# Adapters loaded once, the activation table at the head, key/value weights alternating with the context, and one order list for all steps behind the weight loop

## The chip, the cores and the metric

The kernel runs on the 8 cores of one Trainium2 chip, each core on 2 of the 16 batch elements with all weights; no core talks to another. The metric is the device time of the slowest core in microseconds (us). PE is TensorE (matmuls), ACT ScalarE, DVE VectorE, POOL GpSimd; SP (SyncE) issues nearly all DMAs.

## The reference

Cross attention with low-rank adapters (rank 16) on every projection, float32. Per core: `x` is 2 x 112 x 1024, the context 2 x 375 x 1024; 32 query heads, 8 key/value heads of 32 columns, so 4 query heads share a key head.

```python
def _lora_linear(x, W, A, B):
    return x @ W + 2.0 * (x @ A @ B)
q = _lora_linear(hidden_states, Wq, Aq, Bq)          # 1024 -> 1024
k = _lora_linear(traces, Wk, Ak, Bk)                 # 1024 -> 256
v = _lora_linear(traces, Wv, Av, Bv)                 # 1024 -> 256
scores = einsum('bhqd,bhtd->bhqt', q, k) / sqrt(32)
context = einsum('bhqt,bhtd->bhqd', softmax(scores), v)
return hidden_states + _lora_linear(context, Wo, Ao, Bo)
```

## The kernel before, in words

**Splits.** Each float32 operand of a projection is held as a high part (a copy rounded by ACT) and a low part (the difference, by DVE or POOL), and each product is three matmuls, high·high, high·low and low·high (`mm3`, L484). Small products (adapters, query·key) put the three pairings on top of each other in the partition dimension instead: stacks of 96 partitions, 3 x 32.

**Query projection (L521 to L545).** 16 pieces of the query weight `wq` (256 KB each, the first in two halves) are loaded by SP (L365) between the 8 pieces of `x` (L364); ACT makes `wq_hi` and `x_hi`, DVE `wq_lo`, POOL `x_lo`; PE does 12 matmuls for each piece. PE begins with 12 warm-up matmuls on zeros (L518). Into this loop are put: the loads of the key/value adapters behind piece 9 (L367, L368) and of the query adapters behind piece 11 (L370, L371), each already repeated in HBM to fill 96 partitions (`akv_t`, `bq`) or 96 columns (`aq`); the casts of them on ACT (L763, L764, `ab_hi` L720); eight folds (L497), which put the adapter product into the key/value weights; and `x_a` (L504), the 16 x·A products, behind piece 14. ACT and DVE split the x·A product (L772, L901), and eight matmuls add x·A·B (L542).

**Key/value weights.** `wkv` is loaded in 8 pieces behind `wq`, then the context in 8 pieces for batch 0 and 8 for batch 1 (L372 to L376). DVE adds the fold (`wkv_add`, L840), ACT makes the high part (`kv_hi`), DVE the low part (`kv_lo`, L845). The context is split by ACT and POOL (`ctx_hi`, L454). `keys(b, k)` are the key products of one batch, six matmuls a step (1.03 us of PE at full clock), `values(p, i)` the value products, three a step, 96 in all in 3 pairs p of 16 steps (0.35 us a step).

**Stacks.** Queries and keys are split out of PSUM into stages (`q_hi`/`q_lo` L736/L875, `keys_hi`/`keys_lo` L748/L852), and SP copies them inside SBUF into `q_stack` and `k_stack`: `stack_queries(j)` (L382) is three copies of 224 KB for head group j, `stack_keys(b, j)` (L390) three of 94 KB. In all 12 query and 24 key copies.

**Attention.** There are four units u = (half of the heads, batch), (0,0), (1,0), (0,1), (1,1). For each: 8 pairs of query·key products in natural layout (`natural`, L582) of which DVE takes row maxima (L925); pair 0 and 1 need head group 0, pair 2 and 3 group 1, and so on. The maxima are turned by PE (`turn_max`), negated by ACT (L800), and written by SP into the 97th row of `q_stack` (L409). Then 12 scores (`score`, L620) with the exponential on ACT (L817), sums over tokens on POOL (L472, L478), `pv` (`weigh`, L633), `den` (L652), reciprocals (L932) and the normalisation on DVE (L936), and the split of the result (L822, L942). The second pair of a unit waits until the previous unit's maxima are negated (L571).

**Output.** `wo` is loaded and split in 8 pieces, `o` steps are three matmuls, `o_lora` (L673) the adapter's 16 matmuls on the attention, which need both halves' low parts (L942) and the adapters `ao`, `bo` (L422, L423, cast by ACT L723 to L725 and DVE L858, L863); `o_end` adds its second product.

**What sets the order.** Up to the first keys each engine's program is written out by hand (L372 to L403, L769 to L785, L893 to L910). From there `attention_order` (L111) makes one list ORDER: every kind of step has windows of places in `WINDOWS`, its steps are spread over them and everything is sorted; each engine goes through the list and picks its own kinds. The places are no times, only an order. In ORDER before, SP does wo_in 0, wo_in 1, max 0, max 1, o_ab_in, max 2, and the key copies of batch 1 come with the last step of `keys(1)`; ACT does the key split of batch 1, value split 0, then max 0 (the negation) and goes on to the scores; the casts of the output adapters (`o_ab_hi`) stand behind the last exponential of unit 1.

## Time and profile before

| | us |
|---|---|
| three runs | 157.48, 157.55, 158.06 |
| median | 157.55 |
| span of the profiled execution (slowest core) | 156.8 |
| spans of the 8 cores | 152.0 to 156.8 |
| own time of the profiled execution | not listed apart; the three runs lie 0.7 to 1.3 above its span |
| PE busy | 139.2 (89%) |
| DVE, ACT, POOL busy | 94.3, 72.3, 73.3 |

The span is the time from the first to the last instruction on one core; the time of a run also has what lies around it. The page divides the span into 40 slices of 3.92 us; one digit is a slice, in tenths:

```
PE   5989995769998998899989999986995999999991
PEclk 9999999995999999999999999999998579999999
DMA  6799999999959987699506006967300000110011
```

PE is at 5 and 7 in slices 6 and 8 and nearly full elsewhere; the granted clock of TensorE falls in slices 9, 30, 31 and 32. PE's busy time contains the modelled tails of its matmuls, so small gaps don't show in it. The DMA engines are full up to slice 10 and busy again in the time of the stack copies.

### The profile page before, as it was taken

How to read it: one execution, taken by the hardware profiler on the slowest of the kernel's cores; microseconds unless marked ns; L12 is line 12 of the kernel's file. 1: busy time of each engine (PE TensorE's matmuls, PEld its weight loads, DVE VectorE, ACT ScalarE, POOL GpSimd, SP SyncE). 2: the span in 40 equal slices, each digit the busy share in tenths (PEclk: the TensorE clock that was granted, in tenths of full speed). 3: DMA queues.
4: the chain of work that ended last, by engine and by line, in shares of the span. 5: the costliest groups of instructions: out<-in, count | busy, mean ns of one | idle time of the engine just before them, and what ended most of it. 6: DMA issues, size and time to landing. Idle time of an engine off the chain costs nothing.

```text
span 156.8 us, 2957 instructions; the slowest of 8 cores (152.0 to 156.8 us)
## 1 busy us (share of the span) xinstructions
PE 139.2 (89%) x868; PEld 110.3 (70%) x868; DVE 94.3 (60%) x114; ACT 72.3 (46%) x136; POOL 73.3 (47%) x61
## 2 busy tenths in 40 slices
PE   5989995769998998899989999986995999999991
PEld 4879984759896998998879973433663556637870
DVE  0256437697998207687847778855799248357011
ACT  1557375725996202015056652889495445601000
POOL 3023211440889999100004990799999915600000
PEclk9999999995999999999999999999998579999999
DMA  6799999999959987699506006967300000110011
GB/s 99 167 273 338 274 263 353 282 280 296 298 134 203 223 197 185 131 181 263 119 2 201 4 2 215 263 161 257 150 0 0 0 4 0 59 59 4 0 55 62
DMA packets 13742, 23.75 MB, mean 151 GB/s; under 512 B 1792, under 2 KB 8704, under 8 KB 13728
## 3 DMA queue, kind: packets, MB, share of 16 engines
q1 hardware_dynamic: 13728, 23.57, 56.1%
q8 instruction: 8, 0.13, 0.3%
q14 instruction: 6, 0.05, 0.1%
HBM read 17.56 MB, written 0.92 MB: 118 GB/s over the span
## 4 chain that ended last, share of the span: by engine, by line
PE 40%; SPq 26%; DMA 10%; DVE 9%; issue 8%; ACT 2%; POOL 2%; DVEq 0%; ACTq 0%; POOLq 0%
SPq L394 10%; DMA x_raw<-x_t 7%; SPq L385 6%; PE ps L620 6%; PE ps L486 5%; PE ps L488 5%; PE ps L487 5%; SPq L365 5%; PE ps L633 5%; PE ps L582 4%; PE ps L652 3%; DMA q_stack<-neg_max 3%; SPq L364 2%; POOL prob_sum L478 2%; DVE wq_lo L869 2%
## 5 line engine op out<-in xcount | busy, mean ns | idle before, releaser
L925 DVE TENSOR_REDUCE maxima<-ps 112x2 f32<-112x750 f32 x32 | 29.5, 935 | 15.3 <-PE ps L582 14.3
L817 ACT ACTIVATE probs<-ps 125x448 f32<-125x448 f32 x48 | 25.4, 543 | 22.0 <-PE ps L620 21.8
L472 POOL TENSOR_TENSOR prob_sum<-probs 125x448 f32<-125x448 f32 x16 | 20.2, 1293 | 31.3 <-ACT probs L817 31.3
L486 PE MATMUL ps<-x_hi,wq_hi 128*128 128x224 f32 x64 | 18.6, 291 | 3.8 <-DVE wq_lo L869 3.7
L454 POOL TENSOR_TENSOR ctx_lo<-ctx_raw,ctx_hi 128x376 fp32r<-128x376 f32 (+1 forms) x16 | 17.7, 1143 | 7.2 <-ACT ctx_hi L742 7.2
L869 DVE TENSOR_TENSOR wq_lo<-wq_raw,wq_hi 128x512 fp32r<-128x512 f32 (+1 forms) x17 | 13.4, 807 | 11.8 <-ACT wq_hi L732 11.5
L620 PE MATMUL ps<-q_stack,k_stack 97*125 97x448 f32 x48 | 19.0, 407 | 1.1 <-DMA q_stack<-neg_max 0.9
L487 PE MATMUL ps<-x_lo,wq_hi 128*128 128x224 f32 x64 | 17.9, 280 | 0.0
L488 PE MATMUL ps<-x_hi,wq_lo 128*128 128x224 f32 x64 | 17.9, 280 | 0.0
L582 PE MATMUL ps<-k_stack,q_stack 96*112 96x376 f32 x64 | 16.8, 343 | 1.3 <-DMA k_stack<-k_stage_lo 0.8
L932 DVE RECIPROCAL inverse<-ps 128x112 f32<-128x112 f32 x16 | 12.1, 814 | 7.7 <-PE ps L652 7.7
L486 PEld LDWEIGHTS ps<-x_hi,wq_hi 128*128 128x128 f32 x64 | 12.9, 201 | 5.4 <-issue 5.2
L445 POOL TENSOR_TENSOR x_lo<-x_raw,x_hi 128x224 fp32r<-128x224 f32 x7 | 5.5, 779 | 22.5 <-ACT x_hi L759 22.5
L620 PEld LDWEIGHTS ps<-q_stack,k_stack 97*125 97x125 f32 x48 | 9.2, 193 | 8.6 <-issue 7.6
L486 PE MATMUL ps<-wkv_hi,ctx_hi 128*125 128x256 f32 x48 | 13.7, 286 | 0.0
L487 PE MATMUL ps<-wkv_lo,ctx_hi 128*125 128x256 f32 x48 | 13.4, 280 | 0.0
L488 PE MATMUL ps<-wkv_hi,ctx_lo 128*125 128x256 f32 x48 | 13.4, 280 | 0.0
L486 PE MATMUL ps<-wo_hi,attn_hi 128*112 128x512 f32 x32 | 13.2, 414 | 0.0
L488 PE MATMUL ps<-wo_hi,attn_lo 128*112 128x512 f32 x32 | 12.8, 401 | 0.0
L487 PE MATMUL ps<-wo_lo,attn_hi 128*112 128x512 f32 x32 | 12.8, 399 | 0.0
L487 PEld LDWEIGHTS ps<-x_lo,wq_hi 128*128 128x128 f32 x64 | 12.7, 199 | 0.0
L488 PEld LDWEIGHTS ps<-x_hi,wq_lo 128*128 128x128 f32 x64 | 12.7, 199 | 0.0
(82 smaller groups left out, 289.7 us busy)
## 6 DMA issues: line engine op xcount, KB each, us to landing
wo_raw<-wo SPq DMA_DIRECT2D x8, 512.0 KB, 6.5
wq_raw<-wq SPq DMA_DIRECT2D x15, 256.0 KB, 7.5
wkv_raw<-wkv SPq DMA_DIRECT2D x8, 256.0 KB, 10.1
q_stack<-q_stage_hi SPq DMA_DIRECT2D x8, 224.0 KB, 3.9
ctx_raw<-ctx_t SPq DMA_DIRECT2D x8, 188.0 KB, 8.2
ctx_raw<-ctx_t SPq DMA_DIRECT2D x8, 187.0 KB, 7.9
x_raw<-x_t SPq DMA_DIRECT2D x8, 112.0 KB, 7.2
q_stack<-q_stage_lo SPq DMA_DIRECT2D x4, 224.0 KB, 4.5
```

What stands on the lines that cost most here:

```text
L394: sp.dma_start(kst[n * HD:(n + 1) * HD, j:NKV:JH, c0:c1].bitcast(F32), src[j * HD:(j + 1) * HD, :, c0:c1].bitcast(F32)).then_inc(k_in[b][j ...
L454: pool.tensor_tensor(ct_lo[:, k, c0:c1], ct_raw[:, k, c0:c1], ct_hi[:, k, c0:c1], ALU.subtract).then_inc(ct_lo_set, 1)
L472: pool.tensor_tensor(prob_sum[:, j, :], probs[:, first % SLOTS, j, :], probs[:, (first + 1) % SLOTS, j, :], ALU.add).then_inc(sum_half, 1)
L486: pe.matmul(dst, l_hi, r_hi, start=start, stop=False, skip_group_check=shared)
L487: pe.matmul(dst, l_hi, r_lo, start=False, stop=False, skip_group_check=shared)
L488: return pe.matmul(dst, l_lo, r_hi, start=False, stop=stop, skip_group_check=shared)
L582: mm = pe.matmul(ps[0:NQ, NAT_BANKS[n % 2][e], 0:NTE], qst[0:STK, h * JH + j, r, b, :], kst[0:STK, h * JH + j, cols], start=True, stop=True)
L620: pe.matmul(ps[0:TR, S_BANKS[s % 2], 0:QH], kst[0:STM, g, t0:t0 + TR], qst[0:STM, g, :, b, :], start=True, stop=True).then_inc(st_done, 1)
L817: act.activation(probs[:, n % SLOTS, j, :], ps[0:TR, S_BANKS[(NS * u + i) % 2], 0:QH], ACT.Exp, scale=SM).then_inc(exp_done, 1)
L869: dve.tensor_tensor(wq_lo[n][:, c0:c1], wq_raw[n][:, c0:c1], wq_hi[n][:, c0:c1], ALU.subtract).then_inc(wq_lo_set, 1)
L925: dve.tensor_reduce(maxima[:, u % 2, 2 * i:2 * i + 2], ps[0:NQ, bank:bank + 2, off:off + NT], AX.X, ALU.max).then_inc(max_done, 1)
L932: dve.reciprocal(inv[:, cols], ps[:, DEN_BANK, cols]).then_inc(inv_set, 1)
```

## The change

- `akv_t`, `bkv`, `bq`, `bo` come as 32 rows instead of 96, `aq`, `ao` as 48 columns instead of 96 per piece: 128, 64, 128, 128, 192 and 192 KB for 384, 192, 384, 384, 384 and 384. The raw tiles shrink likewise; ACT writes the second copy by instructions of its own (two for `bkv`, `akv`, `b_stack` each) and by a repeated read for `a_stack`.
- The key/value adapters are loaded behind piece 11, the query adapters behind piece 15. Two folds stay in the loop (behind pieces 14 and 15); six folds, `x_a` and x·A·B (`xa_b`) follow behind it. PSUM banks change for it.
- ACT issues the loads of the two halves of `wq` piece 0 and runs a copy of 4 columns at the very start, so that its table load stands there.
- Each `wkv` piece is loaded directly ahead of the context piece of batch 0 of the same number.
- All hand-written sequences behind the weight loop are taken away; ORDER now holds every step, with new windows for all. Waits: value pair 0 now may run ahead of keys 1 (its bank 3 was a query bank), SP waits for all query stacks before it loads `ao` and `bo`, whose tiles share the query stage's place.

What the new list gives, by engine, up to the first score (numbers are unit or batch, then step):

```
SP   q_st 0-1, k_st 0.0, q_st 2, k_st 0.1-3, q_st 3, o_ab_in, k_st 1.0-1, max 0, k_st 1.2-3, wo_in 0-1, max 1, wo_in 2-7, max 2
PE   fold 2-3, xa, fold 4-5, xab, fold 6, k 0.0, fold 7, k 0.1-7, v 0.0-15, k 1.0, nat 0.0, k 1.1, nat 0.1, k 1.2, nat 0.2, k 1.3, nat 0.3, k 1.4, nat 0.4-5, k 1.5, nat 0.6, k 1.6, nat 0.7, k 1.7, nat 1.0, max 0, v 1.0-1, nat 1.1, v 1.2-3, nat 1.2, v 1.4-6, nat 1.3, v 1.7-9, nat 1.4, v 1.10-12, nat 1.5, v 1.13-14, nat 1.6, v 1.15, v 2.0, score 0.0
ACT  c_hi 0.0, kv_hi 0-1, c_hi 0.1, kv_hi 2, c_hi 0.2, xa_hi, kv_hi 3, c_hi 0.3, kv_hi 4, c_hi 0.4, kv_hi 5, q_hi 0, c_hi 0.5, q_hi 1, kv_hi 6, q_hi 2-3, c_hi 0.6-7, c_hi 1.0, kv_hi 7, c_hi 1.1-7, k_out 0, v_out 0, o_ab_hi, max 0, k_out 1, v_out 1, score 0.0
DVE  kv_add 0-2, kv_lo 0, kv_add 3, kv_lo 1, xa_lo, kv_add 4, kv_lo 2, kv_add 5, kv_lo 3, kv_add 6, kv_lo 4-5, kv_add 7, q_lo 0, kv_lo 6, q_lo 1, kv_lo 7, q_lo 2-3, k_out 0, nat 0.0
```

Before, PE's list ahead of the first score held v 0 and v 1.0-13 and nat 1 whole, now v 0, v 1, v 2.0 and nat 1.0-6. Later on, three places differ: score 1.4 has three pairs of unit 3 behind it instead of ahead; DVE does wo_lo 4, norm 1, the adapters' low parts, at_lo 1, wo_lo 5-7 (before: norm 1, wo_lo 4-5, at_lo 1, wo_lo 6); and PE does pv 2 whole ahead of the first `o_lora` (before: one of its three steps).

```diff
-KVAB_AFTER = 9
-QAB_AFTER = 11
-FOLD_AFTER = (11, 12, 13, 14, 14, 15, 15, 15)
-XA_AFTER = 14
+ACT_LOADS = 2
+KVAB_AFTER = 11
+QAB_AFTER = 15
+FOLD_AFTER = (14, 15)
...
+    "k_out": [(28.47, 29.45), (26.86, 50.81)],
+    "q_st": [(0.01, 29.55)],
...
+    "o_ab_in": [(29.8, 31.0)],
+    "o_ab_hi": [(34.35, 37.07)],
...
+    def runs(kind, counts):
+        sequence([[(kind, u, i) for i in range(n)] for u, n in enumerate(counts)], WINDOWS[kind])
+
+    for kind, counts in (("xa", (1,)), ("xa_hi", (1,)), ("xa_lo", (1,)), ("xab", (1,)), ("q_hi", (2 * HALVES,)),
...
+    akv_t = dram_in("akv_t", [HD, H])
+    bkv = dram_in("bkv", [HD, 2 * KVW])
+    aq = dram_in("aq", [P, KC, 3 * R])
+    bq = dram_in("bq", [HD, H])
...
+                if i >= ACT_LOADS:
+                    sp.dma_start(wq_raw[n][:, c0:c1], wq[h, k, :, c0:c1]).then_inc(wq_in[i], 16)
...
-            for k in range(KC):
-                sp.dma_start(wkv_raw[:, :, k, :], wkv[k]).then_inc(wkv_in[k], 16)
             for b, (c0, c1) in enumerate(K_COLS):
                 for k in range(KC):
+                    if b == 0:
+                        sp.dma_start(wkv_raw[:, :, k, :], wkv[k]).then_inc(wkv_in[k], 16)
                     sp.dma_start(ct_raw[:, k, c0:c1], ctx_t[k, :, c0:c1]).then_inc(ctx_in[b][k], 16)
...
-            for j in range(Q_FIRST):
-                stack_queries(j)
-            sp.wait_ge(folded, KC)
-            stack_keys(0, 0)
-            for j in range(Q_FIRST, JH):
-                stack_queries(j)
-            for j in range(1, JH):
-                stack_keys(0, j)
...
+                elif kind == "q_st":
+                    stack_queries(i)
+                elif kind == "k_st":
+                    if u == 0 and i == 0:
+                        sp.wait_ge(folded, KC)
+                    stack_keys(u, i)
+                elif kind == "o_ab_in":
                     for j in range(JH):
-                        stack_keys(u, j)
-                elif kind == "o_ab_in":
+                        sp.wait_ge(q_in[j], STACK_IN)
                     sp.dma_start(a_raw[:, :, :], ao).then_inc(oab_in, 16)
...
+            pool.tensor_tensor(b_st[2 * HD:3 * HD, :], b_raw[:, :], b_st[0:HD, :], ALU.subtract).then_inc(qab_lo, 1)
             pool.wait_ge(qab_lo, 2)
-            for b, (c0, c1) in enumerate(K_COLS):
-                for k in range(KC):
-                    pool.wait_ge(ct_hi_set, KC * b + k + 1)
-                    pool.tensor_tensor(ct_lo[:, k, c0:c1], ct_raw[:, k, c0:c1], ct_hi[:, k, c0:c1], ALU.subtract
+            for kind, u, i in ORDER:
+                if kind == "c_lo":
...
-                if n == XA_AFTER:
-                    x_a()
-            pe.wait_ge(xa_lo, 1)
-            for h in range(HALVES):
-                for r in range(RH):
-                    c0 = (h * RH + r) * P
-                    mm = pe.matmul(q_dst(h, r), b_st[:, c0:c0 + P], tq_st[:, :], start=False, stop=True,
-                                   skip_group_check=True)
-                    if r % 2:
-                        mm.then_inc(q_done, 1)
+
+            def xa_b():
...
+                    pe.wait_ge(xa_lo, 1)
+                    if b:
+                        pe.wait_ge(wkv_sum, KC)
                 pe.wait_ge(ct_lo_set, KC * b + k + 1)
...
+                if i == 0 and p == 0:
+                    pe.wait_ge(q_lo_set, V_BANKS[0] - Q_BANK + 1)
...
+                act.activation(a_st[:, :, :].rearrange("p k (s e r) -> p (k s) e r", e=2, r=R),
+                               raw.unsqueeze(2).to_broadcast([P, 3 * KC, 2, R]), ACT.Copy, scale=LORA
+                               ).then_inc(done, 1)
+                act.activation(b_st[0:HD, :], b_raw[:, :], ACT.Copy).then_inc(done, 1)
+                act.activation(b_st[HD:2 * HD, :], b_raw[:, :], ACT.Copy).then_inc(done, 1)
...
+            for i, (n, c0, c1) in enumerate(WQ_PIECES[:ACT_LOADS]):
+                act.dma_start(wq_raw[n][:, c0:c1], wq[n % HALVES, n // HALVES, :, c0:c1]).then_inc(wq_in[i], 16)
+            act.wait_ge(tiny_set, 1)
+            act.activation(tiny[:, 4:8], tiny[:, 0:4], ACT.Copy).then_inc(tiny_set, 1)
...
+                    act.activation(bkv_st[0:HD, :], bkv_raw[:, :], ACT.Copy).then_inc(kvab_hi, 1)
+                    act.activation(akv_st[0:HD, :], akv_raw[:, :], ACT.Copy, scale=LORA).then_inc(kvab_hi, 1)
+                    act.activation(bkv_st[HD:2 * HD, :], bkv_raw[:, :], ACT.Copy).then_inc(kvab_hi, 1)
+                    act.activation(akv_st[2 * HD:STK, :], akv_raw[:, :], ACT.Copy, scale=LORA).then_inc(kvab_hi, 1)
+            act.wait_ge(a_zeroed, 1)
+            act.wait_ge(warmed, 1)
+            ab_hi(qab_in, qab_hi)
...
+                elif kind == "c_hi":
+                    ctx_hi(u, i)
+                elif kind == "kv_hi":
+                    kv_hi(i)
+                elif kind == "xa_hi":
+                    act.wait_ge(xa_done, 1)
+                    act.activation(tq_st[:, :], ps[0:LST, XA_BANK, 0:ROWS], ACT.Copy).then_inc(xa_hi, 1)
+                elif kind == "q_hi":
+                    q_hi(i)
+                elif kind == "k_out":
                     keys_hi(u)
...
+                elif kind == "kv_add":
+                    wkv_add(i)
+                elif kind == "kv_lo":
+                    kv_lo(i)
```

## Rows read from the trace of the kernel before

**Rows 1.** Stretches: length, busy PE, PEld, DVE, ACT, POOL; clock, DMA, GB/s

```profile
5.80:33.00 27.20, 23.36 (x184) 22.08 (x183) 14.58 (x19) 14.93 (x27) 7.81 (x8) 1.00 1.02 299
...
105.00:122.50 17.50, 14.25 (x80) 8.84 (x76) 13.38 (x11) 12.24 (x20) 17.50 (x10) 0.95 0.26 91
```

**Rows 2.** Timeline of PE, head: start, us, instruction, [idle before <-releaser]

```profile
1.95 4.13 PE L518 MATMUL ps<-a_even 128*96 128x384 f32 x12 [1.95 <-POOL a_even L435]
...
5.89 0.53 PE L486 MATMUL ps<-x_hi,wq_hi 128*128 128x224 f32 x1
...
13.81 0.34 PE L486 MATMUL ps<-x_hi,wq_hi 128*128 128x224 f32 x1
...
21.81 0.27 PE L488 MATMUL ps<-x_hi,wq_lo 128*128 128x224 f32 x1
...
25.78 0.34 PE L486 MATMUL ps<-x_hi,wq_hi 128*128 128x224 f32 x1 [1.86 <-DVE wq_lo L869]
...
34.53 1.25 PE L497 MATMUL ps<-bkv_stack,akv_stack 96*128 96x512 f32 x2 [1.33 <-DVE wkv_raw L840]
...
42.12 0.41 PE L486 MATMUL ps<-ctx_hi,wkv_hi 128*128 128x376 f32 x1 [0.19 <-issue]
```

**Rows 3.** The timelines of ACT and DVE, head

```profile
3.22 1.28 ACT L759 ACT_TABLE_LOAD   x1 [3.22 <-DMA x_raw<-x_t]
...
35.22 0.69 DVE L845 TENSOR_TENSOR wkv_lo<-wkv_raw,wkv_hi 128x512 fp32r<-128x512 f32 x1 [0.23 <-ACT wkv_hi L753]
...
39.32 0.38 DVE L901 TENSOR_TENSOR xa_stack<-ps,xa_stack 32x224 fp32r<-32x224 f32 x1 [1.01 <-ACT xa_stack L772]
...
43.16 2.21 DVE L875 TENSOR_TENSOR q_stage_lo<-ps,q_stage_hi 128x448 fp32r<-128x448 f32 x4
```

**Rows 4.** Groups of instructions: count, busy us, mean ns, idle before

```profile
L845 DVE TENSOR_TENSOR wkv_lo<-wkv_raw,wkv_hi 128x512 fp32r<-128x512 f32 x5 | 6.2, 1292 | 0.0
...
L510 PE MATMUL ps<-x_hi,a_stack 128*96 128x224 f32 x8 | 3.0, 388 | 0.0
...
L448 POOL TENSOR_TENSOR b_stack<-b_raw,b_stack 32x1024 fp32r<-32x1024 f32 x1 | 2.6, 2601 | 0.2 <-POOL x_lo L445 0.2
...
L764 ACT ACTIVATE akv_stack<-akv_raw 96x1024 fp32r<-96x1024 f32 x1 | 1.0, 1045 | 0.0
```

**Rows 5.** The timeline of SP's queue, stack copies

```profile
44.31 1.44 SPq L385 DMA_DIRECT2D q_stack<-q_stage_hi  x2
...
48.68 1.06 SPq L385 DMA_DIRECT2D q_stack<-q_stage_lo  x1
...
64.33 0.60 SPq L394 DMA_DIRECT2D k_stack<-k_stage_lo  x1
...
74.14 0.57 SPq L409 DMA_DIRECT2D q_stack<-neg_max  x1
```

**Rows 6.** The table of stretches, SP alone: length, clock, DMA share, GB/s

```profile
46.50:49.00 2.50, 1.00 1.02 204
```

**Rows 7.** The timeline of PE, first pair of unit 1 and first score

```profile
69.54 0.50 PE L582 MATMUL ps<-k_stack,q_stack 96*112 96x376 f32 x2
...
79.12 0.44 PE L620 MATMUL ps<-q_stack,k_stack 97*125 97x448 f32 x1 [0.91 <-DMA q_stack<-neg_max]
```

**Rows 8.** The timelines around the output adapters and the first output LoRA

```profile
104.82 0.83 ACT L723 ACTIVATE a_stack<-a_raw 128x768 fp32r<-128x768 f32 x1
...
109.54 0.96 PE L652 MATMUL ps<-prob_sum,ones 125*32 125x448 f32 x8 [1.32 <-POOL prob_sum L478]
...
114.33 4.04 DVE L946 TENSOR_TENSOR wo_lo<-wo_raw,wo_hi 128x1024 fp32r<-128x1024 f32 x2
...
120.31 0.26 PE L685 MATMUL ps<-attn_hi,a_stack 128*96 128x112 f32 x1 [1.93 <-DVE attn_lo L942]
```

**Rows 9.** Stretches, PE alone: length, busy (count), clock, DMA share, GB/s

```profile
121.00:122.00 1.00, 1.00 (x8) 0.50 0.00 0
...
127.00:128.00 1.00, 1.00 (x5) 0.79 0.08 16
```

More of the change, by code:

```diff
@@ L55 @@
 NU = len(UNITS)
-Q_FIRST = 3
 NS = TC * JH
@@ new lines @@
+    "c_lo": [(-53.59, -0.87), (8.63, 38.85)],
+    "kv_add": [(6.65, 22.08)],
+    "kv_hi": [(13.96, 26.58)],
+    "kv_lo": [(12.55, 24.50)],
+    "fold": [(7.06, 19.92)],
+    "k": [(18.03, 27.58), (30.17, 36.25)],
+    "k_out": [(28.47, 29.45), (26.86, 50.81)],
+    "q_st": [(0.01, 29.55)],
+    "k_st": [(16.15, 24.30), (33.04, 39.93)],
+    "v": [(28.86, 29.95), (36.29, 54.88), (36.10, 57.94)],
+    "v_out": [(20.74, 40.79), (31.15, 52.50), (56.13, 58.25)],
+    "nat": [(30.72, 35.90), (35.07, 48.17), (47.47, 59.53), (60.58, 70.54)],
@@ new lines @@
+    "score": [(46.25, 56.49), (57.18, 70.10), (90.26, 104.41), (114.22, 120.25)],
+    "pv": [(61.45, 64.81), (69.78, 70.67), (97.21, 113.45), (119.89, 126.66)],
+    "den": [(59.29, 60.32), (69.43, 75.70), (110.89, 120.91), (114.12, 133.35)],
+    "inv": [(60.59, 65.05), (68.19, 95.90), (110.62, 115.49), (120.05, 125.05)],
+    "norm": [(62.34, 73.21), (93.45, 98.23), (118.00, 118.19), (117.60, 137.39)],
+    "at_hi": [(64.66, 72.64), (99.43, 104.02), (147.57, 151.49), (109.42, 130.42)],
+    "at_lo": [(66.71, 76.32), (96.25, 103.92), (112.24, 125.82), (139.60, 148.82)],
@@ new lines @@
+    "wo_in": [(38.41, 41.90), (54.48, 56.18)],
+    "wo_hi": [(51.21, 55.60), (95.33, 125.82), (72.96, 89.69), (64.60, 106.09), (64.66, 64.74), (89.81, 121.05),
+        (100.96, 116.34), (58.29, 59.72)],
+    "wo_lo": [(51.04, 69.34), (45.87, 71.78), (97.07, 111.44), (92.24, 97.82), (103.25, 104.10),
+        (102.03, 108.70), (73.09, 82.43), (81.65, 98.37)],
+    "o0": [(90.01, 105.25), (114.66, 120.13)],
+    "o1": [(130.95, 149.29), (166.51, 178.12)],
+    "o_lora": [(110.56, 111.58), (146.51, 154.13)],
@@ L189, in build_program @@
         ones, at = place("ones", [TR, HD], F32, at)
+        tiny, at = place("tiny", [P, 8], F32, at)
         maxima, at = place("maxima", [NQ, 2, JH * RH], F32, at)
@@ L212, in build_program @@
         qs_hi, at = place("q_stage_hi", [P, HALVES, RH, ROWS], F32R, r_q)
-        a_raw, a2 = place("a_raw", [P, KC, LST], F32, r_q)
-        b_raw, a2 = place("b_raw", [LST, H], F32, a2)
+        a_raw, a2 = place("a_raw", [P, KC, 3 * R], F32, r_q)
+        b_raw, a2 = place("b_raw", [HD, H], F32, a2)
         assert a2 <= at
@@ L561, in keys @@
                         mm.then_inc(k_done, 1)
-            for k in range(KC):
-                keys(0, k)
             def natural(u, p):
@@ L695, in _ @@
             for kind, u, i in ORDER:
-                if kind == "k":
+                if kind == "xa":
+                    x_a()
+                elif kind == "xab":
+                    xa_b()
+                elif kind == "fold":
+                    fold(i)
+                elif kind == "k":
                     keys(u, i)
@@ L805, in _ @@
                     act.wait_ge(st_done, NS * u + i + 1)
-                    if u == 0 and i < JH:
-                        act.wait_ge(k_in[1][i], STACK_IN)
+                    if u == 0 and i == 2 * JH:
+                        for g in range(JH):
+                            act.wait_ge(k_in[1][g], STACK_IN)
                     if n >= SLOTS and j == 0:
```

212 lines of the change are left out of this document (84 added, 128 removed).

## The prediction

> **What bounds the kernel now.** I read five views in this order. The table of stretches first [rows 1]: the reader is to see that TensorE (PE) stands still for 3.8 us of 5.8 to 33 and for 3.3 of 105 to 122.5; between them it is busy nearly all the time, as the page's slices say. Then PE's timeline [rows 2]: between the first projection matmul at 5.89 and the first key product at 42.12 PE waits 1.86 us for a query weight, 1.33 us for folded weights, and spends 3.0 us on the 16 x·A products [rows 4], 0.187 each where a product of as many columns takes 0.11. Then the timelines of ScalarE (ACT), VectorE (DVE) and GpSimd (POOL) in that stretch [rows 3, 4] and SyncE's queue [rows 5, 6]. That queue is what the chain of waits runs through from 44.3 to 74: 12 copies into the query stack, 24 into the key stack, two loads of the output weight, one behind the other, and last the maxima of unit 0 at 74.14, on which the first score at 79.12 waits. PE has fill work meanwhile (0.91 us of wait before that score, [rows 7]), so a gain in the head counts only as far as it passes this queue. Last, the stretch around the first output LoRA [rows 8] with its clock [rows 9].
>
> The sum is made against the profiled execution, span 156.8 us; the median of the three runs is 157.55, so 0.75 us lie around the span and are added at the end.
>
> **Part 1: the head.** Table load: it runs from 3.22 to 4.50 [rows 3]. Brought forward it frees ACT 1.3 us earlier, but PE is in its 12 warm-up matmuls from 1.95 to 6.08 and the first real one starts at 5.89 [rows 2], so I take 0; without the warm-up as cover it would be worth at most 1.3. The two half loads on ACT's queue spare SP two issues of 0.45 us; at most a part of the 3.8 us goes, which the next term counts.
>
> Adapters: 384+192+384+384 KB become 128+64+192+128 KB. 1152 KB fewer lie ahead of the last query weight (the query adapters also move behind it), at 299 GB/s [rows 1] 3.9 us. PE then runs the loop without DMA waits: 8.4 us for the first weight, 15 more at 12 matmuls of 0.1127 us (71 steps in 8.00 us, [rows 2]) = 20.3, two folds of 0.24: 29.2. The cast of the k/v adapters on ACT costs time by columns, not partitions, and is now four instructions instead of two (the long one takes 1.04 for 1024 columns, [rows 4], the short one half the columns: about 1.5 us more), which holds one query weight for some 0.5: 29.7.
>
> The x·A product now stands behind the loop. ACT is through its 17 casts at about 26; a_stack 0.83 [rows 8], first half of b_stack 1.04, then POOL's 2.60 us for the low part [rows 4]: ready at 30.4. Folds 2 and 3 each wait for a sum on DVE, so x·A starts at about 31, takes 1.8 (full clock) to 3.0 (as now), its split 1.1 (from 38.6, the end of the products, to 39.32 + 0.38 now, [rows 3]): x·A·B at 34.5 to 35, first key product at **36 instead of 42.12**.
>
> Key products of batch 0 need 8 x (fold sum, low part). DVE from 30.1: 7 sums of 0.64, 8 low parts, one 0.38, four query low parts of 0.55 = 7.1 + 8 low parts. These took 1.29 each while POOL worked on ctx_lo [rows 4] and 0.69 alone [rows 3]. All alone 5.5, all beside POOL 10.3: DVE done at 42.7 to 47.5. I take 1.15, since POOL now waits for ACT between its first tiles: **46.3**. The keys of batch 0 end with it at about 46 instead of 51.8. The Trainium skill (SBUF — State Buffer, Who interferes with whom) says that a DVE instruction with two SBUF inputs and a GpSimd one that reads SBUF exclude each other for a whole instruction. By that rule alone every low part is late and DVE ends at 47.5, and by the rows of a DVE without POOL at 42.7; the trace shows both durations.
>
> **Part 2: the stack queue.** The query low parts, which now end at 46.3, ended at 45.37 (43.16 + 2.21, [rows 3]): each is put behind more weight splits. Only two of the 12 query copies (high parts) can go ahead of that. Copies cost 0.6 us of issue, and 1.06 when the engines are full: 24 took 44.31 to 64.93, 0.86 each [rows 5], at a DMA share of 1.02 and 204 GB/s [rows 6]. 22 remain; with the context already in (it ends at about 42) I take 0.74 each: the last is issued at 62.6 and lands 2.4 later (as k_stack now): **T = 65**. Bounds 0.62 and 0.86: T = 62.4 to 67.6. PE covers this with the values of batch 0 (16 x 0.355), now ahead of keys 1. Its new waits, for group 1's keys (about 2 us) and for group 3 at T (2 to 3 us), cost PE most of the lead: from T on it has 0.35+1.03+0.35+1.03+0.35 of products before unit 1's first pair is done, so that pair ends at T+3.1 = 68.1, against 69.9 now [rows 7]. Of a lead of 6 us 1.8 is left.
>
> **Part 3: the output adapters.** In the new list SP loads ao and bo behind the last query stack, and first waits until all query copies have landed (T). ACT has their casts ahead of the negation of unit 0's maxima and of the key split of batch 1. Loads land at T+0.1+0.6+2.6 = T+3.3; casts 0.74+0.95+0.95+0.45 = 3.1 (each less the overlap of some 0.1; the cast of a_stack now starts at 104.82, [rows 8]); negation 0.25: PE may do the second pair of unit 1 at T+6.9, wanted at T+3.8. **A new stall of 3.1 us.** Behind it on ACT: the key split (1.0), DVE's (0.5) to T+8.5; behind that on SP six key copies (6 x 0.62) and the maxima 0.57, landing 1.9 later: T+15. PE reaches the first score after 15 value steps and six pairs, 7.4 us: T+14.3. So the first score is at **T+14.8 = 79.8** at full clock, and the maxima are there at 78.8 now, 0.3 before the score: the whole lead is gone, 1.0 lost.
>
> Clock: the granted clock fell to 0.50 from about 120.6 to 127.3, after an idle of 2 us [rows 8, 9], which cost 6.7/2 = 3.35 us. The stall of 3.1 us can bring the same to the stretch behind it: PE 7.4 us of work would take 2.8 more than the chain of T+14.8 hides. The Trainium skill (TensorE: Matmul & The Clock Gate, HAM oscillation) describes a wait for data that sends PE back to the slow clock. The trace agrees at 120.6; the wait of 1.86 at 25.78 had no such follow-up, so it is no certainty.
>
> **Part 4: from the first score on.** Three value steps (0.36) and three pairs (0.35) fewer lie between score (0,0) and score (1,4), so POOL's sums of unit 1 begin about 2.1 us earlier relative to it, den 1 (1.32 us of wait at 109.54 now) is free 28.6 us after the first score instead of 30.7. DVE then does one output weight (2.1) ahead of the normalisation instead of two (4.04) behind it, and the adapters' low parts (0.56+1.7) ahead of attn_lo. The first output LoRA comes 40.9 us after the first score with pv 2 wholly done; now 41.5 with two steps (1.8) still to do: **2.4 gained**. The idle of 1.93 us ahead of it is then only a wait of about 0.5 for the normalisation, so the clock can stay up there: 3.35 gained. Cover: wo_lo 5 to 7 now run in a row on DVE for 6.3 us; if a product is early it waits there (up to 1.2). The tail from den 3 (139.6) is unchanged. The six loads of wo ahead of the maxima of unit 2 on SP: 3.1 MB, some 12 us from about T+30; score 2 comes a little later still, 0.
>
> **Sum of the forecast** (clock falls behind the new stall, not at the LoRA): 156.8 + 1.0 + 2.8 - 2.4 - 3.35 = 154.85; with 0.75, **155.6**. Own range 154.6 to 157.0.
>
> **Rivals.**
> (a) The clock never falls: the same without 2.8: 152.8. For it: the 1.86 us wait at 25.78 had none. Against: 3.1 us is longer than any PE wait now. With T at 63, 150.8.
> (b) Slower. The place is the negation of unit 0's maxima on ACT behind the output adapters. DVE contended, T = 66, the slow clock behind the new stall (first score at T+17.6 = 83.6, +4.8), and the idle before the LoRA stays because pv 2 waits for a normalisation put behind wo_lo 4: 156.8 + 4.8 - 2.4 = 159.2, with 0.75 160.0. It decides from T of about 65 on with both slow stretches. For it: every term has a row, and the stack queue doesn't get shorter.
> (c) The re-ordered second half gives nothing back (the wait moves from den 1 to another sum on POOL, which is busy all of 105 to 122.5): 156.8 + 3.8 - 3.35 = 157.25, with 0.75 158.0. The same number comes if the change is only hidden behind the stack queue.
>
> **Chances.** Forecast 0.36, (a) 0.22, (b) 0.29, (c) 0.13. Change below 0.5% (0.8 us) can't be told from none: 156.8 to 158.3. Faster: 0.27 of the forecast and (a) = 0.49. Same: 0.07 and 0.11 = 0.18. Slower: (b), 0.02 and 0.02 = 0.33. The range takes in most of (a) and (b): 152.0 to 160.3.
>
> **What would show it.** Query loop ended at about 29.7; first key product near 36; low query parts near 46; last query copy landed near 65; ACT waiting for the loads of a_raw/b_raw and PE standing about 3 us before the second pair of unit 1, the negation of unit 0 near 72; first score at 80 to 83; no wait of PE ahead of the output LoRA. Wrong if the low query parts end before 43, if ACT doesn't stand for the output adapters, or if the first score comes before 77.

## The result, and the profile after

The changed kernel takes **162.42 us** (median of 4 runs, 161.78 to 163.73), the kernel before 157.51 (4 runs, 156.59 to 158.06): a ratio of **1.036**, 95% interval 1.031 to 1.041. It is slower by 4.9 us; the forecast was 155.6, and the time lies above the range too. The ratios leave out executions in which one half of the chip ran at a lower clock or that were over 1.5% above the fastest, the medians have all executions in them, so kernels are compared by their ratios.

The profiled execution of the changed kernel took 161.78 us with a span of 159.9. Its page, the span in 40 slices of 4 us:

```profile
span 159.9 us, 3051 instructions; the slowest of 8 cores (157.7 to 159.9 us)
...
PE   5969996889999649775999999986999849999991
...
PEclk9999999999999996996599999999999986999998
DMA  4999999998449877520357709972700000120012
```

PE dips at 52 to 60, 64 to 76 and 124 to 132, and a lower clock stands behind each (60 to 64, 72 to 80, 128 to 136); the kernel before has two such stretches of the clock. PE dips at 104 to 112 too, behind a wait of 1.41 us, and there the clock stays up. The changed kernel's timeline, PE, SP and ACT, then DVE and POOL (start, us, instruction, idle before and what ended it):

```profile
36.40 0.34 PE L505 MATMUL ps<-ctx_hi,wkv_hi 128*128 128x376 f32 x1
...
73.76 0.94 PE L601 MATMUL ps<-k_stack,q_stack 96*112 96x376 f32 x2 [2.76 <-ACT neg_max L829]
...
83.92 0.37 PE L641 MATMUL ps<-q_stack,k_stack 97*125 97x448 f32 x1
...
111.09 0.96 PE L673 MATMUL ps<-prob_sum,ones 125*32 125x448 f32 x8 [1.41 <-POOL prob_sum L497]
...
123.48 0.29 PE L706 MATMUL ps<-attn_hi,a_stack 128*96 128x112 f32 x1
...
130.30 1.06 PE L673 MATMUL ps<-prob_sum,ones 125*32 125x448 f32 x8 [2.86 <-POOL prob_sum L497]
...
62.69 0.59 SPq L407 DMA_DIRECT2D q_stack<-q_stage_lo  x1
66.52 0.34 SPq L441 DMA_DIRECT2D a_raw<-ao  x1
...
69.95 0.85 ACT L751 ACTIVATE a_stack<-a_raw 128x768 fp32r<-128x768 f32 x1 [17.25 <-DMA b_raw<-bo]
...
73.27 0.24 ACT L829 ACTIVATE neg_max<-ps 16x112 fp32r<-16x112 f32 x1
...
44.60 1.14 DVE L904 TENSOR_TENSOR q_stage_lo<-ps,q_stage_hi 128x448 fp32r<-128x448 f32 x2
...
123.00 6.17 DVE L965 TENSOR_TENSOR wo_lo<-wo_raw,wo_hi 128x1024 fp32r<-128x1024 f32 x3 [1.20 <-ACT wo_hi L857]
...
122.77 7.38 POOL L497 TENSOR_TENSOR prob_sum<-prob_sum,probs 125x448 f32<-125x448 f32 x4
```

The reader is to see a ledger by place. The first key product comes 5.7 us earlier than before (36.40 for 42.12, [rows 2]). The last query copy is issued at 62.69 and has landed by 66.5, when SP's wait for it ends and the adapters are loaded; their casts and the negation hold PE to 73.76. The first score is at 83.92 for 79.12 [rows 7]: all of the lead lost and 4.8 us more. From there to the first output LoRA it takes 39.6 us for 41.2 [rows 7, 8], 1.6 gained, without a wait ahead of it. From the LoRA to the end of the span it takes 36.4 us for 36.5 before: next to nothing gained, for PE waits 2.86 us for the sums of unit 2. 4.8 - 1.6 - 0.1 = 3.1 us, 156.8 to 159.9. The clock behind two of the waits (stretches: length, busy PE, PEld, DVE, ACT, POOL, clock, DMA share, GB/s):

```profile
76.00:80.00 4.00, 4.00 (x19) 3.98 (x19) 2.33 (x4) 0.00 (x0) 0.00 (x0) 0.52 0.33 74
...
131.00:135.00 4.00, 4.00 (x14) 2.92 (x11) 2.99 (x4) 1.09 (x2) 0.44 (x1) 0.57 0.00 0
```

The granted clock is at its lower level (1.2 of 2.4 GHz) for most of these stretches: from 73.8 to about 79.8, which costs half of it, 3.0 us, and from 131.0 to about 134.4, 1.7 us. These two waits are thus paid about twice and one and a half times. A third wait, 2.00 us before 59.34, also has the low clock behind it, to about 62.8; it costs little, as PE still stands 1.03 us for the last query copy at 66.59.

### The profile page after: what moved, and what is told of

It is laid out like the page before. It is cut to its first block, busy times and chain, and to the rows that moved or that the text cites. A ratio compares the mean times of both kernels' runs of the same rounds, so it can differ in the third digit from the quotient of the medians.

```text
span 159.9 us, 3051 instructions; the slowest of 8 cores (157.7 to 159.9 us)
## 1 busy us (share of the span) xinstructions
PE 137.8 (86%) x868; PEld 109.6 (69%) x868; DVE 91.0 (57%) x114; ACT 75.9 (47%) x141; POOL 74.0 (46%) x62
## 4 chain that ended last, share of the span: by engine, by line
PE 46%; SPq 16%; issue 10%; DMA 9%; DVE 6%; POOL 6%; ACT 5%; ACTq 0%; DVEq 0%; POOLq 0%
PE ps L505 8%; PE ps L506 8%; PE ps L507 8%; PE ps L641 7%; SPq L416 6%; POOL prob_sum L497 6%; PE ps L601 5%; DMA wq_raw<-wq 5%; SPq L387 4%; PE ps L654 4%; SPq L407 4%; PE ps L673 3%; DMA q_stack<-q_stage_lo 2%; DVE wkv_lo L875 2%; SPq L385 2%
## 5 line engine op out<-in xcount | busy, mean ns | idle before, releaser
L491 POOL TENSOR_TENSOR prob_sum<-probs 125x448 f32<-125x448 f32 x16 | 19.9, 1271 | 37.9 <-ACT probs L847 37.8
L601 PE MATMUL ps<-k_stack,q_stack 96*112 96x376 f32 x64 | 18.3, 373 | 7.3 <-DMA k_stack<-k_stage_lo 3.3
L505 PE MATMUL ps<-x_hi,wq_hi 128*128 128x224 f32 x64 | 17.7, 277 | 2.8 <-DVE wq_lo L898 2.8
L474 POOL TENSOR_TENSOR ctx_lo<-ctx_raw,ctx_hi 128x376 fp32r<-128x376 f32 (+1 forms) x16 | 17.0, 1090 | 4.3 <-ACT ctx_hi L772 4.1
L601 PEld LDWEIGHTS ps<-k_stack,q_stack 96*112 96x112 f32 x64 | 11.0, 194 | 10.6 <-issue 10.3
L898 DVE TENSOR_TENSOR wq_lo<-wq_raw,wq_hi 128x512 fp32r<-128x512 f32 (+1 forms) x17 | 11.5, 680 | 8.6 <-ACT wq_hi L762 8.2
L505 PE MATMUL ps<-wkv_hi,ctx_hi 128*125 128x256 f32 x48 | 14.6, 305 | 0.1
L505 PEld LDWEIGHTS ps<-x_hi,wq_hi 128*128 128x128 f32 x64 | 12.3, 192 | 3.4 <-issue 3.4
L506 PE MATMUL ps<-wkv_lo,ctx_hi 128*125 128x256 f32 x48 | 14.3, 298 | 0.0
L507 PE MATMUL ps<-wkv_hi,ctx_lo 128*125 128x256 f32 x48 | 14.2, 297 | 0.0
L497 POOL TENSOR_TENSOR prob_sum<-prob_sum,probs 125x448 f32<-125x448 f32 x8 | 12.9, 1648 | 0.0
```

Source lines behind the costliest of these rows:

```text
L474: pool.tensor_tensor(ct_lo[:, i, c0:c1], ct_raw[:, i, c0:c1], ct_hi[:, i, c0:c1], ALU.subtract).then_inc(ct_lo_set, 1)
L491: pool.tensor_tensor(prob_sum[:, j, :], probs[:, first % SLOTS, j, :], probs[:, (first + 1) % SLOTS, j, :], ALU.add).then_inc(sum_half, 1)
L497: pool.tensor_tensor(prob_sum[:, j, :], prob_sum[:, j, :], probs[:, (TC * u + 2) % SLOTS, j, :], ALU.add).then_inc(sum_done, 1)
L505: pe.matmul(dst, l_hi, r_hi, start=start, stop=False, skip_group_check=shared)
L506: pe.matmul(dst, l_hi, r_lo, start=False, stop=False, skip_group_check=shared)
L507: return pe.matmul(dst, l_lo, r_hi, start=False, stop=stop, skip_group_check=shared)
```

## The experiments

Ratios are to runs of the kernel before in the same batch, with their 95% interval; 0.01 is 1.6 us. The median of the kernel before differs by up to 0.9 us between batches (157.19 to 158.12), so differences between experiments are taken from the ratios. "List" is ORDER.

| kernel | median us | ratio | interval |
|---|---|---|---|
| changed | 162.42 | 1.036 | 1.031 to 1.041 |
| e1 adapters late | 160.89 | 1.016 | 1.008 to 1.023 |
| e2 no loads on ACT | 164.38 | 1.035 | 1.029 to 1.041 |
| e3 before, with loads on ACT | 157.20 | 0.994 | 0.990 to 0.998 |
| e4 is e1 and e2 | 161.76 | 1.019 | 1.011 to 1.027 |
| e5 new head, old order | 157.92 | 1.007 | 1.002 to 1.011 |
| e6 is e1, old second half | 164.15 | 1.042 | 1.036 to 1.048 |
| e7 is e1, early query copies | 158.93 | 1.012 | 1.001 to 1.024 |
| e8 is e7, old second half | 163.39 | 1.036 | 1.026 to 1.046 |
| e9 is e7, copies by use | 156.71 | 0.988 | 0.981 to 0.994 |
| e10 is e7, den 2 later | 157.18 | 0.993 | 0.989 to 0.996 |
| **e11 is e9 and e10** | **152.44** | **0.963** | 0.958 to 0.968 |
| e12 is e11, adapters back | 152.75 | 0.967 | 0.961 to 0.974 |
| e13 is e11, 750 KB more, 125 rows | 161.70 | 1.025 | 1.020 to 1.031 |
| e14 is changed, the same | 174.32 | 1.104 | 1.096 to 1.113 |
| e15 is e11, 768 KB more, 128 rows | 156.75 | 0.993 | 0.988 to 0.998 |
| e16 is changed, the same | 168.61 | 1.072 | 1.066 to 1.079 |

**The adapters and the first loads (e1 to e4).**

```diff
 e1, list of the changed kernel
-SP:  ... query copies 3, o_ab_in, max 0, ... max 1, ...
+SP:  ... query copies 3, max 0, ... max 1, o_ab_in, ...
-ACT: ... o_ab_hi, max 0, ... score (1, 11), ...
+ACT: ... max 0, ... score (1, 11), o_ab_hi, ...
 e2, and e4 on top of e1
-ACT_LOADS = 2
+ACT_LOADS = 0
 e3, kernel before: the first two half loads of wq issued by ACT
```

> The changed kernel with two steps of its list moved: SP loads ao and bo behind the maxima of unit 1, and ACT casts them behind the last exponential of unit 1, as before the change. Theory A (the output adapters ahead of the negation of unit 0's maxima cost most of the loss): PE's wait of 2.8 us at the second pair of unit 1 and the slow clock behind it go, SP's idle of 9.3 us ahead of the key copies of batch 1 shrinks, the first score comes at 76 to 78 instead of 82 to 84, and the time falls by 4 to 6 us to 156.5 to 158.5. Rival B (the stack queue is the bound by its own length, the block only fills its idle time): the first score moves by under 2 us and the time stays above 160.5. Rival C (the loss is in the new order behind the first score): the first score moves, but the time by less than half as much.

> The changed kernel with the two half loads of query weight 0 back on SP's queue (the early table load stays). The changed kernel's profiled run took 161.78 us for a span of 159.9, 1.9 more; before it was 0.7 to 1.3. Theory D (a second engine that issues loads adds about 1.1 us outside the span): the run's time less its longest core falls to about 0.8 and the time by about 1 us, with the span within 0.5. Rival: no effect outside the span; the time within 0.4 us of the changed kernel's.

> The kernel before with only the two half loads of query weight 0 issued by ACT. Theory D: the time less the longest core's span rises from about 0.8 to 1.9, and the time to about 158.5. Rival (no effect outside): the time stays within 0.4 us of 157.5, or falls a little by an earlier query weight 1.

> The changed kernel with both edits: output adapters late, and the half loads on SP. If A and D are both right and independent, the gains add: 155.5 to 157.5 us, about 1 us under the run with the output adapters late alone. If B and the rival of D hold: above 160.

e1 gets back 0.020 of the ratio, some 3 us. The place of the adapters was part of the loss, not all of it: the ratio stands for 160.0 us, between theory A's 158.5 and rival B's 160.5, and the first score moved more than B allows and less than A says. Its first score and the denominators of unit 2:

```profile
79.93 0.44 PE L650 MATMUL ps<-q_stack,k_stack 97*125 97x448 f32 x1 [0.96 <-DMA q_stack<-neg_max]
...
127.66 0.96 PE L682 MATMUL ps<-prob_sum,ones 125*32 125x448 f32 x8 [2.90 <-POOL prob_sum L506]
```

The first score came 4 us back between the slowest cores, 2.5 in the middle (the median) of the eight cores (82.8 to 80.3), and the wait before den 2 stayed. The loads on ACT are not the cause: without them the changed kernel has the same ratio (e2), and e1 a ratio that overlaps with its own (e4); in the kernel before they bring 0.3 to 1.5 us (e3). The theory of 1.1 us outside the span fell: that part is 1.5 us in e2 and 1.6 in e3.

**Old order behind the new head, and old second half behind the new first (e5, e6, e8).**

```diff
 e5, list behind the keys of batch 0
-the changed kernel's
+the kernel before's, its order of stack copies too; V_BANKS = (6, 4, 5)
 e6 on top of e1, e8 on top of e7: list behind pair 6 of unit 2
-the changed kernel's
+the kernel before's
```

> The changed kernel up to the keys of batch 0 (adapters once, table load, alternating loads, the new head order), and from there on the order of the kernel before for every engine, its order of stack copies too (query groups 0 to 2, key group 0, query group 3, the other keys) and its banks for the values. Theory A (the loss lies in the new order behind the keys of batch 0): the loss is gone, 155.5 to 158, against 162.4; first score at 75 to 79, where it was 83.9, and no wait of 2 us before the denominators of unit 2. Theory B (the head itself brings a loss, by its start or a clock that falls later): above 159.5. Theory C (the head's lead of 6 us passes the stack queue, once the new order is gone): below 154.

> The kernel with the adapters moved back (160.9), and from the pair 7 of unit 2 on the order of the kernel before. Theory A (of what is left of the loss the larger part comes from the second half: VectorE works off three output weights beside GpSimd's sums of unit 2, 7.4 us for four instead of 5.4, the wait of 2.9 us for them before den 2, and the low clock behind it): no wait over 1 us before den 2, those four sums at 5.5 to 6.2 us, time 157.5 to 159. Theory B (what is left comes from the first half, the first score at 80.3 instead of 76 to 79): no gain, 160 to 161.5, or the wait only moves to another sum.

> Both edits of the two runs before together. If they are independent, the gains add: 154.5 to 156.5, below the kernel before. If both only recover the same wait, it is no better than the better of them alone.

e5 is 4.5 us faster than the changed kernel: the loss lies behind the keys of batch 0. It is not faster than the kernel before either, though its first key product is at 37.92. The queue of copies in e5 tells why:

```profile
46.14 1.14 DVE L936 TENSOR_TENSOR q_stage_lo<-ps,q_stage_hi 128x448 fp32r<-128x448 f32 x2
...
47.36 0.58 SPq L441 DMA_DIRECT2D q_stack<-q_stage_lo  x1
...
58.61 0.94 PE L635 MATMUL ps<-k_stack,q_stack 96*112 96x376 f32 x2 [3.79 <-DMA k_stack<-k_stage_lo]
```

The last query low parts end at 47.3 (45.4 before, [rows 3]), and from there the copies run as before; PE reaches the first pair at 58.61 (59.0 before) after a wait of 3.79 us. The lead ends at the queue: the first score is at 77.6 in the middle of the eight cores, as in the kernel before.

e6 was a miss, and so was e8. I expected the old second half to remove the den 2 wait; in e6 it stayed at 2.37 us and six waits between 94 and 126 came on top, 4.4 us together, for row maxima, a negation, an exponential and the attention's low parts. Unit 1's sums started late on POOL:

```profile
105.37 4.51 POOL L525 TENSOR_TENSOR prob_sum<-probs 125x448 f32<-125x448 f32 x4 [8.57 <-ACT probs L881]
...
133.95 0.96 PE L707 MATMUL ps<-prob_sum,ones 125*32 125x448 f32 x8 [2.37 <-POOL prob_sum L531]
```

Behind either first half (e6, e8) the old second half costs some 4 us. So behind these first halves the new second half is better than the old one. That a second half fits the state in which its first half leaves units 1 to 3 is my reading; no run shows which of the moved steps costs the 4 us.

**The order of the copies (e7, e9).**

```diff
 e7, on top of e1
-ACT: ... kv_hi 5, q_hi 0, 1, kv_hi 6, q_hi 2, 3, ... DVE: ... kv_lo 5, q_lo 0, kv_lo 6, q_lo 1, kv_lo 7, q_lo 2, 3
+ACT: ... q_hi 0 to 3, kv_hi 5, kv_hi 6, ...          DVE: ... q_lo 0 to 3, kv_lo 5, kv_lo 6, kv_lo 7
-SP:  q 0, q 1, k 0, q 2, k 1, k 2, k 3, q 3
+SP:  q 0, q 1, q 2, q 3, k 0, k 1, k 2, k 3
 e9, on top of e7
-SP:  q 0, q 1, q 2, q 3, k 0, k 1, k 2, k 3
+SP:  q 0, q 1, q 2, k 0, k 1, k 2, q 3, k 3
-SP:  k 0 and k 1 of batch 1, max 0, k 2 and k 3 of batch 1
+SP:  max 0, k 0 to k 3 of batch 1
```

> The kernel with the adapters moved back (160.9), with the query splits in front of the last three weight splits on ScalarE and VectorE, and all 12 query copies in front of the first key copy on SyncE. Theory B (the stack queue, whose last query copy lands at 67 instead of about 59, is what is left of the loss): the last query copy is issued before 54, the waits of TensorE before pairs 2 and 6 of unit 0 (2.4 and 1.1 us) go, the keys of batch 0 end 1 to 2 us later, first score at 76 to 78, time 157.5 to 159. Theory A (second half): the first score comes earlier, but the gain is lost in the waits for GpSimd's sums: over 160.

> The kernel with early query copies (158.9, its waits of TensorE: 2.95 us before pair 0 of unit 0, 1.05 before the first score, clock at 0.52 from 56 to 60), with SyncE's copies in the order query groups 0 to 2, key groups 0 to 2, query group 3, key group 3, and the maxima of unit 0 ahead of the key copies of batch 1. Theory W (the time is TensorE's work plus its waits plus the low clock behind them, and the head's lead can be kept where the copies come in the order of their use): wait before pair 0 under 1 us, none before the first score, first score at 75 to 77, time 153.5 to 156. Theory Q (the queue of 24 copies sets the time whatever their order): the wait only moves to pair 2, 4 or 6, time over 157.5.

e7's ratio is 0.003 below e1's, 0.5 us, and the intervals overlap: no gain is shown (its median lies 2 us lower, but so does the kernel before in its batch, by 0.9). The last query copy is issued at 51.39, as expected before 54, but the first score on the slowest core comes at 80.11 instead of 76 to 78. The trace shows that a wait had been traded for another: key group 0 stood behind query group 3, and the clock was low behind that wait.

```profile
49.41 1.89 SPq L440 DMA_DIRECT2D q_stack<-q_stage_hi  x2
...
57.13 0.94 PE L634 MATMUL ps<-k_stack,q_stack 96*112 96x376 f32 x2 [2.95 <-DMA k_stack<-k_stage_lo]
...
56.00:60.00 4.00, 2.87 (x9) 2.89 (x10) 0.94 (x1) 0.00 (x0) 1.63 (x1) 0.52 0.63 147
```

e9 issues the copies in the order in which the pairs use them, and the maxima of unit 0 ahead of the key copies of batch 1; what each of the two moves brings was not measured apart. The first pair no longer waits, the clock holds, and the first score comes at 76.4 (80.11 in e7), with no wait, though the first key product on this core is 2 us later than on e7's:

```profile
56.00:60.00 4.00, 4.00 (x24) 3.80 (x23) 2.12 (x3) 0.07 (x1) 3.87 (x1) 1.00 0.72 163
...
76.40 0.37 PE L673 MATMUL ps<-q_stack,k_stack 97*125 97x448 f32 x1
```

**The denominators of unit 2 (e10), and both (e11).**

```diff
 e10 on top of e7, e11 on top of e9
-PE:  ... score (3, 2), den 2, score (3, 3), ...
+PE:  ... score (3, 6), den 2, score (3, 7), ...
-ACT: ... score (2, 11), wo_hi 5, ...
+ACT: ... score (2, 7), wo_hi 5, score (2, 8), ...
```

> The kernel with early query copies (158.9, wait of 2.86 us before the denominators of unit 2, clock at 0.50 to 0.71 from 127 to 131), with these denominators three scores later in the order (behind score 6 of unit 3) and ScalarE's cast of output weight 5 ahead of the exponential of score 8 of unit 2. Theory W: the wait falls below 1 us and the low clock goes, 155 to 157. Theory P (GpSimd, busy from 102 to 126.6 without a gap, sets the end, as everything behind those sums follows them): the wait goes but comes back before the last output steps, 158 to 159.5.

> Both of these orders together. Theory W: the gains add, 151 to 154, below the kernel before. Theories Q and P: no better than 157.

e10's wait falls from 2.86 to 0.42 us and the clock stays at 1.00 from 124 to 132:

```profile
129.16 0.96 PE L706 MATMUL ps<-prob_sum,ones 125*32 125x448 f32 x8 [0.42 <-POOL prob_sum L530]
```

The ratio falls by 0.019, 3.1 us. The four sums still take 7.40 us, so POOL's slow sums did not set the end; the place of den 2 did. The cast of output weight 5 moved with it and was not tried alone. e11 takes both and is **3.7% faster than the kernel before**. Its slowest core:

```profile
69.95 0.57 SPq L455 DMA_DIRECT2D q_stack<-neg_max  x1
...
77.78 0.37 PE L673 MATMUL ps<-q_stack,k_stack 97*125 97x448 f32 x1
...
104.94 0.96 PE L705 MATMUL ps<-prob_sum,ones 125*32 125x448 f32 x8 [1.34 <-POOL prob_sum L529]
...
PEclk9999999959999999999999999999999999999998
```

From the first key product (40.19 on this core) to the first score it takes 37.6 us, 47.5 in the changed kernel; from there to the LoRA 39.5 in both. One low stretch of the clock is left, behind a wait for a query weight. The head differs between the cores of one execution: in e11 the first key product comes between 35.75 and 40.19, and the core where it comes last is the slowest one.

**Adapters back in their place (e12).** The list of e11, with `o_ab_in` and `o_ab_hi` ahead of `max 0` again, as in the changed kernel.

> The kernel with both fixes (152.4), the loads and casts of the output adapters back where the change has them, ahead of the maxima of unit 0 on SyncE and on ScalarE. Theory S (the casts cost only what they end behind the last maximum of unit 0; here the last query copy lands at about 63 and not at 66.5, the loads 4 us behind it, the casts of 3.1 us end at about 70.6, and the negation is wanted at 69.6): the stall of TensorE before pair 1 of unit 1 is 1 to 1.5 us, time 153 to 154.5. Theory F (their place costs the same as in the changed kernel, whatever the copies' order): stall of 2.8 us with the low clock behind it, 155 to 156.5.

```profile
65.23 0.85 ACT L783 ACTIVATE a_stack<-a_raw 128x768 fp32r<-128x768 f32 x1 [11.21 <-DMA b_raw<-bo]
...
69.04 0.63 PE L633 MATMUL ps<-k_stack,q_stack 96*112 96x376 f32 x2 [1.61 <-ACT neg_max L861]
```

Theory S is the nearer one. The stall is 1.61 us for 2.76, with some 3.5 us of low clock behind it, and the ratio is 0.005 above e11's, 0.7 us, with overlapping intervals. From the first key product to the first score it takes 39.0 to 41.1 us on the eight cores, 37.5 to 37.8 in e11. So the place still costs at least 1.5 us up to the first score, of which the time shows little. What cost 3 us in e1's comparison costs less where the query copies land earlier: the place and the late copies hurt together.

**What the head is worth (e13 to e16).**

```diff
 on top of e11 (e13, e15) and of the changed kernel (e14, e16), in SP's queue
                 if n == KVAB_AFTER:
+                    e13, e14: three loads wq[0, p, 0:125, :] into v, 250 KB each
+                    e15, e16: three loads wkv[k] into wkv_raw, k = 5 to 7, 256 KB each
                     sp.dma_start(bkv_raw[:, :], bkv)
```

> The kernel with both fixes (152.4), with three more loads of 250 KB each (query weights again, into the tile of the values, which nothing reads) in SyncE's queue ahead of the first adapters: 750 of the 1152 KB that the change takes away are sent again ahead of the last query weights. At 299 GB/s they take 2.5 us. Theory L (the head's lead reaches the end once the orders behind it are in the order of use): first key product and end 2 to 3 us later, 154.5 to 156. Theory H (the lead is hidden behind the stack queue in every version): within 0.8 of 152.4.

> The changed kernel (162.4) with the same three loads. Theory L/Q (in the changed kernel the last query copy and what hangs on it set the first score; the lead reaches it only in part): 163 to 164.5. Theory H: no change, within 0.8 of 162.4. Above 165: the lead counts whole here too, and the loss of the orders behind it was larger than the comparison with the kernel before says.

> As the run with three extra loads in the best order, but the loads are such as the kernel has (three k/v weights of 256 KB and 128 rows, sent once more ahead of the first adapters, 768 KB, 2.6 us at 299 GB/s). The three loads of 125 rows held the next x and query weight back by 9 to 10 us, so they were no measure of the saved bytes. Theory L (the head's lead reaches the end): loop end, first key product and time 1.5 to 3 us later than 152.4, 154 to 155.5. Theory H (the lead is hidden): within 0.8.

> The changed kernel (162.4) with the same three extra loads. Theory L: as much later as in the best order, 164 to 165.5. Theory H: within 0.8 of 162.4.

e13 and e14 put in far more delay than meant: the x piece behind the three loads of 125 rows landed 12.8 us after its issue, and PE stood for 7.14 and 7.71 us before a query weight.

```profile
31.01 0.53 PE L541 MATMUL ps<-x_hi,wq_hi 128*128 128x224 f32 x1 [7.14 <-DVE wq_lo L935]
```

They show only that some 11 us lost in the head are lost at the end (9.9 and 10.8 us by the ratios). The loads of 128 rows are the measure; SP also waits for them ahead of k/v weight 5, and its queue shows no gap there. On e16's slowest core the first key product is at the place it has before the change:

```profile
42.23 0.34 PE L510 MATMUL ps<-ctx_hi,wkv_hi 128*128 128x376 f32 x1
...
79.11 0.57 PE L606 MATMUL ps<-k_stack,q_stack 96*112 96x376 f32 x2 [2.78 <-ACT neg_max L834]
```

768 KB moved it by 5.8 us there. In the middle of the eight cores they moved it by 5.1 us in e16 and 4.7 in e15, the end of the last query low part by 5.1 and 4.7, the first score by 4.8 and 5.0, and the time, by the ratios, by 5.7 and 4.8 us. Theory H, that the lead is hidden, fell in both; so did theory L's sizes, for the bytes cost nearly twice what 299 GB/s says. With the order given, a later head reaches the end whole: it delays the query splits, and so the queue, as much as the keys. The lead of e5 did not count because in that order the query splits came no earlier than before (last low part at 45.8 in the middle of the cores, 44.8 before). Put together: with its head as late as before (41.5 for 41.5 in the middle of the cores), the changed kernel costs 11 us more than the kernel before (168.61 for 157.67 in the same batch), and the head gives between 5 and 6 of them back. These 11 us hold all of the change but its early head. That they are the list's is supported by e11, which changes nothing but the list and gets back 11.5 by the ratios.

## Why the prediction was wrong

**Right, by its own steps.** First key product near 36 (36.40); low query parts 45.7 for 46.3; last query copy issued at 62.69 for 62.6; the stall before the second pair of unit 1 (2.76 us for 3.1, end of the wait 73.76 for T+6.9 = 73.4) with the low clock behind it; first score 83.92, for which T+14.8+2.8 with T as measured gives 84.1; no wait ahead of the LoRA. The query loop ended at 30.7 for 29.7, and not as forecast: it was to run without waits but for some 0.5 us, and PE waited 1.50 us before 9.98 and 1.29 before 26.24.

**T, a smaller miss.** The last query copy had landed at 66.5 for 65. I had it issued at the right time and let it land 2.4 us later, as a copy into the key stack does; it took 3.8. The page of the kernel before has the figure for this copy:

```profile
q_stack<-q_stage_lo SPq DMA_DIRECT2D x4, 224.0 KB, 4.5
```

So the first score, forecast at 82.6 with the low clock, came 1.3 us later. Rival (b), with T = 66 and the first score at 83.6, had this half. The sum also took the loss from 78.8, where the maxima are there before; the first score is at 79.12, so its own terms gave 0.7 and not 1.0 lost.

**The step that failed: part 4's gain behind the first score.** The sum lets 2.4 us be gained there by the order and 3.35 by the clock, 5.75 together. From the first score to the end of the span it takes 77.7 us before (156.8 - 79.12) and 76.0 now (159.9 - 83.92): 1.7 gained. The LoRA came at 123.48 for a forecast 82.6 + 40.9 = 123.5, but by luck: 1.3 us late at the first score, and a stretch that was 1.3 shorter than forecast. From the LoRA on the forecast leaves 31.35 us and it took 36.4: 5.1 us missing. 2.86 of them are the wait before den 2 and 1.7 the low clock behind it; 0.5 is not assigned.

The sum had no term for POOL's sums of unit 2. The kernel before:

```profile
120.80 5.40 POOL L478 TENSOR_TENSOR prob_sum<-prob_sum,probs 125x448 f32<-125x448 f32 x4
...
129.01 0.94 PE L652 MATMUL ps<-prob_sum,ones 125*32 125x448 f32 x8
```

There these sums end at 126.2, 47.1 us after the first score, and PE comes to den 2 only at 129.01, 8.7 us after the first product of the LoRA, at the low clock and with two steps of pv 2 in between. In the changed kernel the sums end at 130.15, 46.2 us after the first score, only 0.9 earlier; PE, with pv 2 done and the clock up, wants den 2 at 127.44, 4.0 us after that product. What was gained ahead of the sums is given back waiting for them. The list also puts den 2 one score earlier, behind score (3, 2) and not (3, 3), which neither the list of the change nor the prediction names. I had named the cover, three output weights in a row on DVE for 6.3 us (6.17 measured), and priced it as at most 1.2 us of waiting for the weights. The price came on another engine: POOL's four sums took 7.38 us beside them, 1.85 each, where those of unit 1 took 5.57 and those of unit 2 before 5.40. Two of the 2.86 us are this, by an estimate from 7.38 less 5.40; the rest is PE's earlier arrival. The Trainium skill (SBUF — State Buffer, Who interferes with whom) says that a DVE instruction with two SBUF inputs and a GpSimd instruction that reads SBUF contend for a shared port pair that one of them holds for its whole instruction. The trace agrees, with 1.85 us for a sum beside DVE's low parts. e10 shows that the slow sums need not cost: with den 2 placed later PE waits 0.42 us for sums that take as long.

This is rival (c)'s mechanism, to which I gave 0.13, on top of rival (b)'s first half.

**The base.** I added 0.75 us for what lies around the span, the median of the runs less the span of the profiled execution. In the runs since, each with its own spans, it is 1.5 to 1.7 us for the kernel before and 1.8 to 1.9 for the changed one, 1.1 more than I added; the profiled span of 156.8 was a long one (the slowest cores of the other runs have mostly 155 to 157). Why the changed kernel has 0.3 more around its span is open: without loads on ACT it is 1.5 (e2, e4), but so it is in e13 and e14, which have them, and with them the kernel before stays at 1.6 (e3).

The 6.8 us between 155.6 and 162.42 are thus 1.0 at the first score (83.92 less the 82.9 that the sum implies), 4.05 behind it, 1.1 around the span, and 0.6 by which the profiled execution is faster than the median.

**The chances.** Rival (b) at 160.0 lies closest, and it had 0.29, but only its first half came about: the idle ahead of the LoRA, which it kept, is gone, and the low clock came at den 2 instead. That its span of 159.2 is near the measured 159.9 is in part luck. The two mechanisms, (b)'s and (c)'s, are about different engines and stretches and could both hold; I treated them as alternatives, so that the range ended at 160.3.

**What the change is about.** Its head works, and measured by putting bytes back it is worth 5 to 6 us. The list behind it spends 11. By the ratios, undone one behind the other: the adapters ahead of the negation 3.2 us (e1), the early query splits and copies 0.5 (e7, within the noise), then the copies by use with max 0 ahead 3.9 (e9), den 2 later 3.9 (e11). These shares hold in this order only: the first three act on one queue, and moving the adapters back once the others are repaired (e12) costs 0.7 and not 3.2.

## What to carry to other kernels

A gain at the head is worth what of it reaches the next shared queue: look for the instruction whose end opens the queue (here the last low part of the queries), not for the first product that comes earlier. In a queue of copies, put them in the order in which their readers come, and a short transfer that releases an engine ahead of the long rows of copies (e9 does both at once). Where an engine is made to come earlier to a result, ask when the engine that makes the result is done: only the later of the two counts. Where a long wait of TensorE is forecast, give the low clock behind it a price and a chance, check every other wait of that order at the same time, and let two bad mechanisms add up before closing the range.
